# Graph attention on one core: the last piece by pairs of row tiles, the last sums in three groups

## The edit

The four transfers of the very last piece get a semaphore each. The piece is turned, split and added by pairs of row tiles, each pair over all 1024 columns, in place of units of 256 columns over all tiles; the number of transposes and matmuls stays the same. The last block's sums then end in three groups: tiles 0 to 2 by ScalarE and GpSimd with VectorE's `invert` and `finish`, tiles 3 to 5 and tiles 6 and 7 by VectorE alone (`end`). Each group has a store of its own. The check of `seen` moves from in front of the last sums to behind them.

```diff
+FIRST_TILES, FIRST_BANKS = 3, 2
+LAST_GROUPS = [(3, 6, 2, 4), (6, 8, 4, 6)]
...
-            for b in range(NB):
+            for b in range(NB - 1):
                 sp.wait_ge(y_done, b + 1)
                 sp.dma_start(out_rows[:, b:b + 1], blocks(y)).then_inc(y_out, 16)
-                if b < NB - 1:
-                    sp.dma_start(blocks(x_block), x_cols[:, b + 1:b + 2]).then_inc(x_block_in, 16)
-            sp.wait_ge(y_out, 16 * NB)
+                sp.dma_start(blocks(x_block), x_cols[:, b + 1:b + 2]).then_inc(x_block_in, 16)
+            for i, (lo, hi) in enumerate([group[0:2] for group in LAST_GROUPS] + [(0, FIRST_TILES)]):
+                sp.wait_ge(y_done, NB + i)
+                sp.dma_start(out_rows[:, NB - 1, lo * D:hi * D],
+                             y[:, lo:hi].rearrange("p t d -> p (t d)")).then_inc(y_out, 16)
+            sp.wait_ge(y_out, 16 * (NB + len(LAST_GROUPS)))
...
+                    last_piece = b == NB - 1 and v == SUPERS - 1
                     pool.dma_start(edges[:, v, g], adj_rows[:, b, g * PAIR:(g + 1) * PAIR, v * SCOLS:(v + 1) * SCOLS]
-                                   ).then_inc(slot_in[v], 16)
+                                   ).then_inc(last_in[g] if last_piece else slot_in[v], 16)
...
+            combine(NB - 1, FIRST_TILES)
+            attend(NB - 1, FIRST_TILES)
...
+            act.wait_ge(combined, NB - 1)
+            act.wait_ge(used, NB * UNITS - 2)
+            for i in range(FIRST_BANKS):
+                o, n = i * PER_BANK * 2 * W, PER_BANK * 2 * W
+                act.activation(last[:, o:o + n], acc[:, i, 0:n], ACT.Copy).then_inc(drained, 1)
...
+            def turn_pair(g):
+                u = UNITS - GTILES + g
+                pe.wait_ge(last_in[g], 16)
+                pe.wait_ge(turn_read, (NB - 1) * UNITS + u - TURN_RING + 1)
+                for q in range(SUB):
+                    for k in range(PAIR):
+                        o = (q * PAIR + k) * P
+                        ins = pe.transpose(turned[:, u % TURN_RING, o:o + P],
+                                           edges[:, SUPERS - 1, g, k, :].bitcast(BF16)[:, q:q + SUB * (P - 1) + 1:SUB],
+                                           ident_b[:])
+                ins.then_inc(turn_done, 1)
+            def add_pair(g):
+                r = (UNITS - GTILES + g) % MASK_RING
+                for k in range(PAIR):
+                    for m in range(2):
+                        idx = (g * PAIR + k) * 2 + m
+                        bank, o = idx // PER_BANK, idx % PER_BANK * 2 * W
+                        mask = masks[:, r, m].bitcast(F8).rearrange("p (q k i c) -> p q k i c", q=SUB, k=PAIR, c=PAIR)
+                        for q in range(SUB):
+                            for c in range(PAIR):
+                                chunk = (UNITS - SUB + q) * PAIR + c
+                                ins = pe.matmul(acc[:, bank, o:o + 2 * W], mask[:, q, k, :, c],
+                                                (val1, val2)[m][:, chunk, :], start=False,
+                                                stop=q == SUB - 1 and c == PAIR - 1, skip_group_check=True)
+                ins.then_inc(used, 1)
...
-                    if n < UNITS:
+                    pairs_from = UNITS if ahead else UNITS - GTILES
+                    if n < pairs_from:
                         turn(b, n)
                     elif ahead:
                         turn(b + 1, n - UNITS)
-                    add(u)
+                    elif n < UNITS:
+                        turn_pair(n - pairs_from)
+                    if u < pairs_from:
+                        add(u)
+                    else:
+                        add_pair(u - pairs_from)
...
+                    pair_of = n - (NB * UNITS - GTILES)
                     v.wait_ge(turn_done, n + 1)
-                    v.wait_ge(sign_done, n + 1)
                     if n >= MASK_RING:
                         v.wait_ge(used, n - MASK_RING + 1)
-                    v.tensor_tensor(masks[:, r, 1], edge, signs[:, u % SIGN_RING], ALU.bitwise_and)
-                    v.scalar_tensor_tensor(out=masks[:, r, 0], in0=signs[:, u % SIGN_RING], scalar=-1, in1=edge,
+                    if pair_of < 0:
+                        v.wait_ge(sign_done, n + 1)
+                        lower, upper, side, bits = masks[:, r, 0], masks[:, r, 1], signs[:, u % SIGN_RING], edge
+                    else:
+                        v.wait_ge(sign_done, NB * UNITS)
+                        lower, upper, bits = (ap.rearrange("p (q n) -> p q n", q=SUB)
+                                              for ap in (masks[:, r, 0], masks[:, r, 1], edge))
+                        side = signs[:, :, pair_of * P:(pair_of + 1) * P]
+                    v.tensor_tensor(upper, bits, side, ALU.bitwise_and)
+                    v.scalar_tensor_tensor(out=lower, in0=side, scalar=-1, in1=bits,
                                            op0=ALU.bitwise_xor, op1=ALU.bitwise_and).then_inc(split_done, 1)
...
+            def end(lo, hi, first_bank, next_bank, units):
+                n = hi - lo
+                v.wait_ge(coef_ready, 4)
+                v.wait_ge(used, units)
+                factors = coef[:, (NB - 1) * TILES:NB * TILES, :].rearrange("p t k -> p (t k)")
+                for i in range(first_bank, next_bank):
+                    k = min(PER_BANK, 2 * TILES - i * PER_BANK) * 2
+                    o = i * PER_BANK * 2
+                    ins = v.tensor_tensor(last[:, o * W:(o + k) * W].rearrange("p (n w) -> p n w", w=W),
+                                          acc[:, i, 0:k * W].rearrange("p (n w) -> p n w", w=W),
+                                          factors[:, o:o + k].unsqueeze(2).to_broadcast([P, k, W]), ALU.mult)
+                link(ins)
+                g_sums, g_tot, g_dst = sums[:, lo:hi], total[:, lo:hi], att[:, lo:hi]
+                link(v.tensor_tensor(g_sums[:, :, 0:2], g_sums[:, :, 0:2], g_sums[:, :, 2:4], ALU.add))
+                link(v.tensor_tensor(g_tot, g_sums[:, :, 0], g_sums[:, :, 1], ALU.add))
+                link(v.tensor_scalar(lone[:, lo:hi], g_tot[:, :, D], 0.0, None, ALU.is_equal))
+                link(v.scalar_tensor_tensor(out=den[:, lo:hi], in0=lone[:, lo:hi], scalar=float(N), in1=g_tot[:, :, D],
+                                            op0=ALU.mult, op1=ALU.add))
+                v.reciprocal(inv[:, lo:hi], den[:, lo:hi])
+                link(v.tensor_tensor(g_dst, h_sum[:].unsqueeze(1).to_broadcast([P, n, D]),
+                                     lone[:, lo:hi].unsqueeze(2).to_broadcast([P, n, D]), ALU.mult))
+                link(v.tensor_tensor(g_dst, g_tot[:, :, 0:D], g_dst, ALU.add))
+                link(v.tensor_tensor(g_dst, g_dst, inv[:, lo:hi].unsqueeze(2).to_broadcast([P, n, D]), ALU.mult))
+                v.wait_ge(x_block_in, 16 * NB)
+                v.wait_ge(y_out, 16 * (NB - 1))
+                v.scalar_tensor_tensor(out=y[:, lo:hi], in0=g_dst, scalar=0.0, in1=x_block[:, lo:hi], op0=ALU.max,
+                                       op1=ALU.add).then_inc(y_done, 1)
+            end(*LAST_GROUPS[0], NB * UNITS - 1)
+            invert(NB - 1, FIRST_TILES)
+            end(*LAST_GROUPS[1], NB * UNITS)
+            finish(NB - 1, FIRST_TILES)
...
             v.wait_ge(turn_read, NB * UNITS)
             link(v.tensor_scalar(seen[:].bitcast(U32), seen[:].bitcast(U32), STRANGE, None, ALU.bitwise_and))
             v.tensor_reduce(odd[:], seen[:].bitcast(U32), AX.X, ALU.max).then_inc(odd_ready, 1)
-            b = NB - 1
-            v.wait_ge(coef_ready, 4)
-            factors = coef[:, b * TILES:(b + 1) * TILES, :].rearrange("p t k -> p (t k)")
-            for i in range(BANKS):
-                if i < BANKS - 1:
-                    v.wait_ge(bank_done, b * (BANKS - 1) + i + 1)
-                else:
-                    v.wait_ge(used, NB * UNITS)
-                n = min(PER_BANK, 2 * TILES - i * PER_BANK) * 2
-                o = i * PER_BANK * 2
-                ins = v.tensor_tensor(last[:, o * W:(o + n) * W].rearrange("p (n w) -> p n w", w=W),
-                                      acc[:, i, 0:n * W].rearrange("p (n w) -> p n w", w=W),
-                                      factors[:, o:o + n].unsqueeze(2).to_broadcast([P, n, W]), ALU.mult)
-            link(ins)
-            link(v.tensor_tensor(sums[:, :, 0:2], sums[:, :, 0:2], sums[:, :, 2:4], ALU.add))
-            link(v.tensor_tensor(total, sums[:, :, 0], sums[:, :, 1], ALU.add))
-            link(v.tensor_scalar(lone[:], total[:, :, D], 0.0, None, ALU.is_equal))
-            link(v.scalar_tensor_tensor(out=den[:], in0=lone[:], scalar=float(N), in1=total[:, :, D], op0=ALU.mult,
-                                        op1=ALU.add))
-            v.reciprocal(inv[:], den[:])
-            link(v.tensor_tensor(att, h_sum[:].unsqueeze(1).to_broadcast([P, TILES, D]),
-                                 lone[:].unsqueeze(2).to_broadcast([P, TILES, D]), ALU.mult))
```

(46 more changed lines are left out.)

## The program it belongs to

```python
h = relu(layernorm(x))
e = h @ a[:64] + (h @ a[64:]).T            # 8192 x 8192
e = where(e > 0, e, 0.2 * e)
att = softmax(where(adj > 0, e, -9e15), axis=1)
out = x + relu(att @ h)
```

## The kernel as it stood

| What | us |
|---|---|
| median of three runs | 694.0 |
| profiled execution | 692.76 |
| its span | 691.0 |
| TensorE busy in it | 607.5 (88%) |
| ScalarE busy in it | 576.5 (83%) |
| VectorE busy in it | 555.6 (80%) |
| VectorE, AND on `seen` (L933), start and length | 676.02, 0.43 |
| GpSimd, reduction over partitions (L595), start and length | 677.30, 0.38 |
| last store of the output (L439), start of its issue | 686.27 |
| that store, issue to landing | 2.0 |

### One profiled run, no edit

One profiled execution on the slowest core, in us unless ns is written; L12 is line 12 of the kernel. 1 busy time (PEld: TensorE's weight loads), 2 busy tenths in 40 slices (PEclk: granted clock), 3 DMA queues, 4 the chain that ended last, 5 costly groups with the idle time before them and its releaser, 6 DMA issues.

```text
span 691.0 us, 23354 instructions
## 1 busy us (share of the span) xinstructions
PE 607.5 (88%) x10437; PEld 602.8 (87%) x10437; DVE 555.6 (80%) x900; ACT 576.5 (83%) x585; POOL 327.7 (47%) x363
## 2 busy tenths in 40 slices
PE   0107999999999999999999999999989998999893
PEld 0007999999999999999999999999989898898893
DVE  6696999888886988888887888788867776777776
ACT  5107899999996999799997999799969987799850
POOL 3988995349832935375226533464227423411000
PEclk9999999999999999999999999999999999999997
DMA  9999999999999999999999999999999999999930
GB/s 176 105 116 107 107 107 107 107 107 107 107 108 107 115 121 107 128 107 107 126 110 107 107 107 128 107 107 108 128 107 107 107 109 126 107 107 107 128 32 17
DMA packets 73270, 75.00 MB, mean 109 GB/s; under 512 B 4432, under 2 KB 70096, under 8 KB 73168
## 3 DMA queue, kind: packets, MB, share of 16 engines
q0 software_dynamic: 69632, 67.13, 103.3%
q1 hardware_dynamic: 3536, 6.36, 2.8%
HBM read 272.70 MB, written 2.10 MB: 398 GB/s over the span
## 4 chain that ended last, share of the span: by engine, by line
PE 82%; DVE 6%; ACT 4%; issue 3%; POOL 2%; DMA 2%; SPq 0%; DVEq 0%; ACTq 0%
PE acc L707 64%; PE turned L694 16%; ACT work L647 3%; DMA h<-in_x 2%; PE acc L758 1%; POOL last L531 1%; DVE s_raw L807 1%; DVE work L886 1%; DVE seen L890 1%; POOL edges L451 0%; DVE quo L816 0%; DVE last L946 0%; DVE neg_t L822 0%; ACT val L622 0%; DVE quo L817 0%
## 5 line engine op out<-in xcount | busy, mean ns | idle before, releaser
L647 ACT ACTIVATE work<-s_row,t 128x1024 int8<-128x1024 f32 x512 | 540.1, 1163 | 15.4 <-DVE work L886 11.6
L707 PE MATMUL acc<-val,work 128*128 128x130 f16 x8192 | 518.0, 220 | 0.0
L707 PEld LDWEIGHTS acc<-val,work 128*128 128x128 fp8e5 x8192 | 484.9, 97 | 0.0
L451 POOL DMA_DIRECT2D edges<-in_adj x256 | 184.3, 723 | 247.0 <-PE turned L694 193.1
L885 DVE TENSOR_TENSOR work<-turned,work 128x512 int32<-128x512 int32 x256 | 176.5, 689 | 109.4 <-PE turned L694 109.1
L694 PE MATMUL turned<-ident_b,edges 128*128 128x128 bf16 x2048 | 162.9, 220 | 42.6 <-DMA edges<-in_adj 19.9
L890 DVE TENSOR_TENSOR seen<-turned,seen 128x512 int32<-128x512 int32 x256 | 175.0, 684 | 0.0
L886 DVE SCALAR_TENSOR_TENSOR work<-work,turned 128x512 int32<-128x512 int32 x256 | 173.3, 677 | 0.0
L694 PEld LDWEIGHTS turned<-ident_b,edges 128*128 128x128 bf16 x2048 | 132.2, 114 | 46.1 <-issue 23.7
L667 ACT ACTIVATE last<-acc 128x390 f32<-128x390 f32 (+1 forms) x42 | 15.5, 477 | 22.1 <-PE acc L707 22.1
L463 POOL TENSOR_TENSOR last<-last,coef 128x2080 f32<-128x2080 f32 x7 | 25.8, 3687 | 4.5 <-ACT last L667 4.3
(11 more groups left out here) (103 smaller groups left out, 187.1 us busy)
## 6 DMA issues: line engine op xcount, KB each, us to landing
edges<-in_adj POOLq DMA_DIRECT2D x256, 256.0 KB, 42.4
h<-in_x SPq DMA_DIRECT2D x4, 512.0 KB, 6.4
last<-in_x SPq DMA_DIRECT2D x8, 256.0 KB, 8.5
out<-last SPq DMA_DIRECT2D x8, 256.0 KB, 6.1
a_b<-in_L_gnn_a SPq DMA_DIRECT2D x1, 64.0 KB, 12.7
```

Source lines behind the costliest of these rows:

```text
L451: pool.dma_start(edges[:, v, g], adj_rows[:, b, g * PAIR:(g + 1) * PAIR, v * SCOLS:(v + 1) * SCOLS]).then_inc(slot_in[v], 16)
L647: ins = act.activation(side[:, :, c], s_row[:, b * ROWS:(b + 1) * ROWS], ACT.Sign, bias=t[:, chunk:chunk + 1], scale=1.0)
L707: ins = pe.matmul(acc[:, bank, o:o + 2 * W], mask[:, k * P:(k + 1) * P, c], (val1, val2)[m][:, u * PAIR + c, :], start=u == 0 and c == 0 a ...
```

## On the chip

Run time went up by 0.67%.

The changed kernel takes 698.5 us, the median of six runs (697.0 to 699.87), where the kernel before takes 693.97 us in six runs (693.07 to 694.29) of the same comparison: a ratio of 1.0067, with a 95% interval from 1.0051 to 1.0083. It is slower by 4.5 us. The profiled execution took 699.15 us and has a span of 697.4 us.

The account below looks back on a forecast made before the run. It took the closing chain through `rare` to bound the kernel: y 0.8 us earlier, then check and reduction behind it, put `rare` 1.0 to 1.7 us later, giving 695.4 us, range 693.6 to 697.8.

Parts of the forecast that it names:

- the flag and not the store sets the end: Kernel's end: TensorE's drain came 4.4 us after `rare`; the store, issued at 686.27, landed in 2.0 us.
- the wait of 0.46 us for the last piece: TensorE's turning of the last piece: claimed to go on without waiting for the whole piece, saving 0.46 us.
- the additions end near 679.1: TensorE's last additions: 5.70 us for the last three units, ending near 679.1, the next-to-last pair at 677.3.
- 4.1 us for the three middle tiles and 3.3 us for the last two: VectorE's last sums: durations scaled by elements, with about 0.16 us fixed in each instruction.
- the 0.8 us by which y was to come earlier: End of VectorE's sums: last y written at about 685.4, only 0.8 us earlier than before.
- 677.3 + 4.1 + 0.6 + 3.3 + 0.3: VectorE's end: start at 677.3, middle tiles 4.1, inversion 0.6, last two tiles 3.3, first three 0.3 us.
- the check, moved behind the sums: VectorE after the last y: check of `seen`, formerly under the additions, now adds 0.43 and 0.69 us.
- GpSimd's reduction with its hand-offs, 0.38 us on the page and perhaps more: GpSimd behind the check: 0.38 us or more, formerly hidden by eight microseconds of slack, now in the chain.
- the two ends of the forecast for the flag, 687.3 and 688: When `rare` is written: 687.3 to 688, some 1.0 to 1.7 us later, and the kernel's end with it.

## Afterwards

### Why the direction was right and the size wrong

The forecast was 695.4 us, 1.4 us more than before, for one reason: the check of `seen` now stands behind the last sums. That reason held. The measured 698.5 us is 4.5 us more, and the main cause of the rest is another: the change gave GpSimd products and sums in the last block, ahead of its reduction over partitions. GpSimd needs 5.8 us from its configuration (686.2) to the reduction (691.96) when it comes from other work, and that now lies at the end of the chain that sets the time, where before it lay under 50 us of idle time. With the reduction alone left out the flag `rare` came at 689.06 in place of 692.54 in two executions that were alike up to there, and the kernel took 696.09 us, 2.8 us above the kernel before in place of 4.5. Of the 4.83 us by which the flag came later, the clock's part taken off, this change of work is 2.86 (the sum is below). The Trainium skill, GPSIMD Engine Reference, section 2.1 Instruction dispatch, states that the first call of a newly loaded kernel (a routine of GpSimd's own) pays a load of about 6 us, without an instruction in the profile that shows it. The 5.8 us between the two instructions here agree in length; that a load fills them no run shows.

- That the flag and not the store sets the end: right. In seven profiled executions, of the two kernels and five variants, the span ended 4.7 to 5.1 us after the flag, and it did so whether the flag came at 686.31 or at 692.54.
- That the wait of 0.46 us for the last piece goes, and the additions end near 679.1: right. In the changed kernel with the first three tiles finished on VectorE too, whose clock held near 657, the turning of the last piece begins at 666.03 with no wait, and the additions end at 679.16 (673.38 + 5.78).
- That VectorE needs 4.1 us for the three middle tiles and 3.3 us for the last two: right only for VectorE by itself. In that same run, with no work of GpSimd beside it, it took 4.06 us (679.50 to 683.56) and 3.31 us (683.48 to 686.79); in the changed kernel it took 4.59 us (678.78 to 683.37) and 3.87 us (683.77 to 687.64). The additions whose inputs both lie in SBUF took 0.88, 0.57, 0.82 and 0.48 us beside GpSimd's products and sums, and 0.57, 0.36, 0.43 and 0.29 us when GpSimd had none: 1.1 us in all. That ate the 0.8 us by which y was to come earlier. (The forecast's own terms, 677.3 + 4.1 + 0.6 + 3.3 + 0.3, give 685.6 for the last y and not its 685.4, so 0.6 us and not 0.8.) The multiplications that read PSUM were not slowed (0.75 and 0.76 us). The Trainium skill, SBUF — State Buffer, section Who interferes with whom, says that a VectorE instruction with two SBUF inputs contends with a GpSimd instruction that reads SBUF, and one with at most one SBUF input, outside the two-port modes, does not. The trace agrees on both.
- That the check, moved behind the sums, adds 0.43 and 0.69 us and a short reduction: right as long as GpSimd is ready. Moved alone in the kernel before, it brought the flag 1.8 us later and the time 1.3 us up, to 694.81 us.
- The step that failed: "GpSimd's reduction with its hand-offs, 0.38 us on the page and perhaps more". The term took the reduction's own length and left out what comes before it; it was sized from a row in which GpSimd had been ready long before. In the changed kernel the reduction, still 0.38 us long, started 2.98 us after its input was there, not 0.13, and 6.2 us after GpSimd's last product. Between the two ends of the forecast for the flag, 687.3 and 688, lie 0.7 us for "perhaps more"; it needed 2.86 us.
- A second term was missing, and smaller: the forecast had no clock in it. TensorE's granted clock fell near 657 in the profiled execution, which put its end off by 1.4 us; of the six runs three took 697.0 to 697.86 us and three, at a lower mean clock, 699.15 to 699.87 us.

The flag's delay adds up. It came 6.23 us later in the profiled execution; 1.40 us of that is the clock's fall in one unit near 657. Of the 4.83 us left, 0.27 is y that came later (687.91 - 1.40 against 686.24), 1.70 is what the check costs behind y (1.77 from y to the flag in the kernel before with the check moved, against 0.07), and 2.86 is the rest of the way from y to the flag (4.63 - 1.77): the part of GpSimd's change that VectorE's work didn't hide. The forecast had minus 0.8, 1.8 to 2.5 and nothing in their place. The 1.4 us compares two executions, so it is good to a few tenths, and the 0.27 with it.

The parts do not come off one by one. With VectorE's check alone put back in front, the kernel took 699.13 us, no better, since GpSimd's 6.2 us run beside VectorE's work and end last. With the reduction put in front too it took 700.78 us, since GpSimd then stood for 6.96 us before its next product and VectorE waited 5.75 us for the sums. What the grouping itself is worth: with all groups on VectorE, so that GpSimd changes its work where nobody waits, and the check still behind, the kernel took 696.15 us, still 2.6 us above the kernel before. Its profiled span is 2.7 us longer: 1.70 us is the check's place, 0.55 us the last y (686.79 in place of 686.24), and some 0.4 us the stretch from the flag to the end (5.1 us in place of 4.7). So even with GpSimd out of the way the grouping brought y no earlier. Why the stretch behind the flag differs by a few tenths from kernel to kernel was not tried, nor was the grouping with GpSimd idle and the check in front.

### What to carry to other kernels

An instruction of 0.38 us brought a silent preparation of some 6 us with it here: before work is put in front of a rare operation of GpSimd, look in the trace for a configuration instruction of the same line and at how long before the operation it stands. An engine that is idle at the end is not free if its next task is of another kind, and where two kinds of task must meet there, the change between them wants a stretch in which nobody waits. A duration read where everything was ready tells nothing of the wait in front of the same instruction at the end of a chain; that wait is a term of its own.

### What the runs showed of the hardware that was not expected

GpSimd pays for the change of work in both directions: 5.8 us from its configuration to the reduction, and 6.96 us from the reduction's end (677.07) to the next product (684.04), with nothing in the profile behind the configuration but an idle time put down to "issue". The way back has a pair of configuration instructions too, at 677.0 on the line of the product. Such pairs stand in these traces at the kernel's start, in front of the reduction, and between the reduction and the product that follows it; in the kernel without the reduction there is none after the start, and between one product and the next there is none in any of the seven kernels.

One of GpSimd's own instructions was longer beside VectorE's additions as well: its sum of 195 elements took 0.73 us, and 0.53 us when VectorE stood idle. Its sum of 390 elements was not (0.88 and 0.87 us).

After 2.0 to 2.4 us of idle time near 655, TensorE's granted clock fell in three of the seven profiled executions and held in four, though the code is the same up to there: 0.60 in the stretch 656 to 660 of the changed kernel after 2.01 us, with a unit of 3.39 us, and 1.00 with all groups on VectorE after 2.33 us, with a unit of 2.01 us. The lower level is 1.2 GHz, the full one 2.4. The longer idle time did not bring the fall; what decides it was not tried. Nor does each fall reach the end: the changed kernel had one at 575 too, a unit of 3.40 us, and at 650 it was 0.2 us behind the kernel before.
